# Gathering and dotting listed rows in four equal pieces per group of tiles

## The diff under test

A group of four tiles is cut into four pieces of nearly equal numbers of chunks (22 chunks give 5, 6, 5, 6). GpSimd and VectorE go piece by piece; a ring of 8 semaphores counts what has landed of each piece. The own rows of a tile are fetched with its first chunk. A chunk waits for the mixing of the tile that held its slot, where before the whole tile's slots had to be free ahead of its first chunk. ScalarE's step on the own rows moves from the beginning of a step to its end.

```diff
-QR, XR, X1R = 5, 5, 5
+QR, XR, X1R, QP = 5, 5, 5, 8
-def gathered(u):
-    return 16 * sum(K_OF[v] + 1 for v in range(u % QR, u + 1, QR))
-def freed_by(u):
-    need = CHUNK0[u + 1] - RING
-    return 0 if need <= 0 else next(v for v in range(NT + 1) if CHUNK0[v] >= need)
+TILE_OF = [u for u in range(NT) for _ in range(K_OF[u])]
+PIECE0 = [CHUNK0[u - u % GROUP] + u % GROUP * (CHUNK0[u - u % GROUP + GROUP] - CHUNK0[u - u % GROUP]) // GROUP for u in range(NT)]
+PIECE0.append(CHUNK0[NT])
+def piece(p):
+    return range(PIECE0[p], PIECE0[p + 1])
+def opens(c):
+    return c == CHUNK0[TILE_OF[c]]
+def opened_in(u):
+    return next(p for p in range(NT) if PIECE0[p + 1] > CHUNK0[u])
+def gathered(p):
+    return 16 * sum(1 + opens(c) for v in range(p % QP, p + 1, QP) for c in piece(v))
...
-                def gather(u):
+                def gather_own(u, p):
                     if u % GROUP == 0:
                         wait(pool, idx_ready, u // GROUP - NG // 2 + 1)
                     wait(pool, dots_done, CHUNK0[max(0, u - QR + 1)])
                     wait(pool, x_ready, u - QR + 1)
                     pool.indirect_dma_start(out=own_src[:, u % QR, :, :]...
-                                            ).then_inc(y_in[u % QR], 16)
-                    wait(pool, mix_done, freed_by(u))
-                    for n in range(K_OF[u]):
-                        pool.indirect_dma_start(out=y_src[:, (CHUNK0[u] + n) % RING, :], out_offset=None, in_=qy_rows,
+                                            ).then_inc(y_in[p % QP], 16)
+                def gather(p):
+                    wait(pool, dots_done, PIECE0[max(0, p - QP + 1)])
+                    for c in piece(p):
+                        u = TILE_OF[c]
+                        n = c - CHUNK0[u]
+                        if opens(c):
+                            gather_own(u, p)
+                        if c >= RING and (c == PIECE0[p] or TILE_OF[c - RING] != TILE_OF[c - RING - 1]):
+                            pool.wait_ge(mix_done, TILE_OF[c - RING] + 1)
+                        pool.indirect_dma_start(out=y_src[:, c % RING, :], out_offset=None, in_=qy_rows,
                                                 in_offset=bass.IndirectOffsetOnAxis(ap=idx[:, u, n:n + 1], axis=0)
-                                                ).then_inc(y_in[u % QR], 16)
+                                                ).then_inc(y_in[p % QP], 16)
...
                 def own_rows(u):
-                    act.wait_ge(y_in[u % QR], gathered(u))
+                    p = opened_in(u)
+                    act.wait_ge(y_in[p % QP], gathered(p))
...
                 for step in range(LAST_STEP):
                     if at(step, TURN_MIX) is not None:
                         leave_mix(step - TURN_MIX)
-                    if at(step, OWN) is not None:
-                        own_rows(step - OWN)
...
                     if at(step, NORM) is not None:
                         norms(step - NORM)
+                    if at(step, OWN) is not None:
+                        own_rows(step - OWN)
...
-                def dots(u):
-                    dve.wait_ge(y_in[u % QR], gathered(u))
-                    for n in range(K_OF[u]):
-                        c = CHUNK0[u] + n
+                def dots(p):
+                    dve.wait_ge(y_in[p % QP], gathered(p))
+                    wait(dve, routed, p - VALUES)
+                    for c in piece(p):
+                        u = TILE_OF[c]
+                        n = c - CHUNK0[u]
                         wait(dve, dots_done, c - JUNK + 1)
-                        if n == 0:
-                            wait(dve, routed, u - VALUES)
```

More of the change, by code:

```diff
@@ L784, in attend_listed @@
         rank_out, rk_in = sem("rank_out1"), sem("rk_in1")
-        y_in, x_ready = [sem(f"y_in{r}") for r in range(QR)], sem("x_ready")
+        y_in, x_ready = [sem(f"y_in{r}") for r in range(QP)], sem("x_ready")
         x1_out, y2t_out = [sem(f"x1_out{r}") for r in range(X1R)], [sem(f"y2t_out{r}") for r in range(2)]
@@ L1066, in routes @@
                     step = min(NT - 1, u + VALUES)
-                    wait(dve, dots_done, CHUNK0[step + 1])
+                    wait(dve, dots_done, PIECE0[step + 1])
                     wait(dve, routed, u)
```

## What the kernel has to compute

```python
x + _L0_gnn_ref(_layernorm(x), adj, ...)      # x: 4096 x 512, adj: 4096 x 4096, about 4 ones per row
    q = y @ W_q.T + b_q;  k = y @ W_k.T + b_k;  v = y @ W_v.T + b_v
    z = (q @ k.T) / sqrt(512) * adj
    z = where(z == 0, -10000, z)
    out = relu(softmax(z, axis=1) @ v)
...
x + _L0_ffn_ref(_layernorm(x), ...)           # a light network for all rows, a heavy one for 512 chosen rows
```

## Where the time went without the edit

| what | value |
|---|---|
| time, median of 3 runs | 1018.88 us (1013.1 to 1019.93) |
| the profiled execution, its time | 1017.46 us |
| its span | 1015.7 us |
| TensorE busy | 692.3 us (68%) |
| VectorE busy | 605.6 us (60%) |
| GpSimd busy | 500.8 us (49%) |
| ScalarE busy | 477.5 us (47%) |
| gathers of listed rows, 160 issues | first at 271.6 us, last at 600.3 us |
| last product with the value weights | begins at 666.2 us |

### One profiled run, no edit

One profiled execution on the slowest core, in us unless ns is written; L12 is line 12 of the kernel. 1 busy time (PEld: TensorE's weight loads), 2 busy tenths in 40 slices (PEclk: granted clock), 3 DMA queues, 4 the chain that ended last, 5 costly groups with the idle time before them and its releaser, 6 DMA issues. The chain is left out here.

```text
span 1015.7 us, 10423 instructions
## 1 busy us (share of the span) xinstructions
PE 692.3 (68%) x3174; PEld 332.5 (33%) x3174; DVE 605.6 (60%) x1668; ACT 477.5 (47%) x710; POOL 500.8 (49%) x453
## 2 busy tenths in 40 slices
PE   6575667568306878098598999944568564538997
PEld 2332333334102333043243444422234241224443
DVE  4998847889554564462876976541537557654411
ACT  4866888679312335063456676641462442202200
POOL 3434566785377774617457740000788884622001
PEclk9677789789757978589799999966788876957999
DMA  9999999999475566728677871226536840211000
GB/s 354 399 410 353 345 378 403 354 410 369 133 241 172 171 189 203 211 92 226 208 252 231 274 231 64 83 93 253 184 127 226 302 143 33 78 47 42 1 11 32
DMA packets 81424, 211.47 MB, mean 208 GB/s; under 512 B 13138, under 2 KB 14162, under 8 KB 80852
## 3 DMA queue, kind: packets, MB, share of 16 engines
q1 hardware_dynamic: 58388, 139.86, 36.9%
q0 software_dynamic: 22976, 70.90, 22.8%
HBM read 167.11 MB, written 43.61 MB: 207 GB/s over the span
## 5 line engine op out<-in xcount | busy, mean ns | idle before, releaser
L834 POOL DMA_INDIRECT y_src<-qytab,idx x160 | 162.1, 1013 | 85.8 <-issue 64.5
L1021 DVE CUSTOM_DVE_ANT_0 dot_junk<-own_src,y_src,rk 128x512 f32<-128x512 f32 x160 | 110.3, 749 | 93.6 <-DMA y_src<-qytab,idx 90.8
L450 DVE FIND_INDEX8 raw<-ones,adj_sb 128x8 uint32<-128x1032 f32 x128 | 154.5, 1226 | 0.0
L867 PE MATMUL u_bank<-y_src,diag 128*128 128x512 f32 x320 | 147.1, 607 | 4.2 <-ACT diag L929 4.2
L885 PE MATMUL o_bank<-wv,mix_t 128*128 128x512 f16 x384 | 102.3, 423 | 67.9 <-DVE mix_t L1053 67.9
L559 ACT ACTIVATE counted_junk<-adj_sb 128x4096 f16<-128x4096 uint32 x32 | 115.9, 3621 | 14.3 <-DMA adj_sb<-in_adj 14.3
L680 PE MATMUL ps_q<-m_hl,y_t 128*128 128x512 f16 x384 | 105.9, 416 | 12.5 <-ACT q L576 6.6
L384 POOL TENSOR_SCALAR y<-xg,mv,rstd 128x512 f32<-128x512 f32 x32 | 66.9, 2091 | 34.4 <-DMA qytab<-y 33.6
L867 PEld LDWEIGHTS u_bank<-y_src,diag 128*128 128x128 f32 x320 | 59.6, 194 | 69.1 <-issue 68.0
L885 PEld LDWEIGHTS o_bank<-wv,mix_t 128*128 128x128 f16 x384 | 38.2, 106 | 123.0 <-DVE mix_t L1053 70.8
L1785 PE MATMUL ps_o<-w2l_hl,light_g_hl 128*128 128x512 f16 x192 | 56.7, 442 | 16.9 <-DVE res L1631 9.4
(11 more groups left out here) (336 smaller groups left out, 1386.3 us busy)
## 6 DMA issues: line engine op xcount, KB each, us to landing
adj_sb<-in_adj SPq DMA_DIRECT2D x32, 2048.0 KB, 11.9
xg<-in_x SPq DMA_DIRECT2D x8, 1024.0 KB, 13.9
qytab<-y SPq DMA_DIRECT2D x32, 256.0 KB, 11.5
qytab<-q SPq DMA_DIRECT2D x32, 256.0 KB, 11.2
x1tab<-x SPq DMA_DIRECT2D x32, 256.0 KB, 3.3
y2ttab<-y_t SPq DMA_DIRECT2D x32, 256.0 KB, 2.0
y_in_t<-y2ttab SPq DMA_DIRECT2D x8, 1024.0 KB, 8.2
res<-x1tab SPq DMA_DIRECT2D x8, 1024.0 KB, 6.3
```

What stands on the lines that cost most here:

```text
L450: last = dve.max_index(raw[:, t // GROUP % 2, t % GROUP, r * FIRST:(r + 1) * FIRST], ones8[:, :], adj_sb[:, t % ADJ, r, :])
L834: pool.indirect_dma_start(out=y_src[:, (CHUNK0[u] + n) % RING, :], out_offset=None, in_=qy_rows, in_offset=bass.IndirectOffsetOnAxis(ap=id ...
L867: pe.matmul(u_bank[b][:, :], diag[:, (CHUNK0[u] + n) % DIAGS, :], y_src[:, (CHUNK0[u] + n) % RING, :], start=(n == 0), stop=False, skip_gr ...
L1021: dve.tensor_tensor_reduce(out=dot_junk[:, c % JUNK], in0=own_src[:, u % QR, 0], in1=y_src[:, c % RING], scale=1.0, scalar=rk[:, TILES[u], ...
```

## A guess before measuring

No engine was taken as full mid-stage; waits between engines bound it. GpSimd's stops (37.4 us) and TensorE's idle time (41.7 us) each gave about 40 us, of which 36 were taken: 983 us, range 964 to 1004.

## On the chip

The edit saved 3.7% of the run time.

The changed kernel takes 978.09 us (median of 4 runs, 976.61 to 981.69) beside 1017.57 us for the kernel before (4 runs, 1013.1 to 1019.93). The ratio is 0.9627, with a 95% interval of 0.9587 to 0.9667: 39.5 us less.

The account below looks back on a forecast made before the run.

Parts of the forecast that it names:

- Step 1: Gather, dot and mix stage: VectorE's in-order dots await whole tiles, delaying the low half; TensorE waits 66.6 us, once 26.9.
- Step 2: Same stage: GpSimd's stops of 10.20, 9.56 and 17.60 us, from whole-tile slot waits and halted mixing, can be saved: 37.4 us.
- Step 3: Same stage: GpSimd's stops (37.4 us) and TensorE's idle time (41.7 us) both give about 40 us; 36 taken, all on path.
- The other side: ScalarE's late own-row step stops GpSimd some 10 us at five later groups; about 1030 us; slower by over 1%: 0.05.

## Looking back

### Why the prediction was right

**The cause.** The gain of 39.5 us (1017.57 to 978.09 us) comes mainly from one wait, TensorE's for the low half of the mix. VectorE forms that half behind a step's dots, and those behind the wait for the rows. Before, at the first tile of 16 rows, VectorE waited 22.96 us for the rows, dotted them for 10.8 us, and TensorE idled 26.94 us behind it, 14.6 of them while the rows were still missing (406.2 to 420.8 us) and 10.8 during the dots. With three to six rows to wait for and dot in every step, and rows that come sooner, TensorE's waits for the low half sum to 29.5 us in place of 66.6, and none is longer than 5.2 us. The runs that separate the parts, each beside 1014.84 us for the kernel before:

| kernel | us | TensorE's wait for the low half, us |
|---|---|---|
| before | 1014.84 | 67.9 |
| finer slot waits alone, tile by tile | 993.55 | 47.8 |
| all of the change but even dots | 999.5 | 50.2 |
| all of the change but the finer slot waits | 983.76 | 30.6 |
| all of the change but ScalarE's move | 976.36 | 28.8 |
| the whole change (measured apart from the others, beside 1017.57 for the kernel before) | 978.09 | 29.5 |

(The waits are those from 268 to 680 us of each profiled execution; on that stretch the kernel before has 67.9 us, on the shorter one used ahead of the prediction 66.6.) The time follows this wait: it falls by 20.1, 17.7, 37.3 and 39.1 us in the four kernels in the middle of the table, and they save 21.3, 15.3, 31.1 and 38.5 us. Of the parts, the pieces (gathers, counts and dots piece by piece) bring the more: 31.1 us with the old slot rule, where the finer slot waits alone bring 21.3. With the finer slot waits there already, and ScalarE's step at its old place, the pieces bring another 17.2 us (993.55 to 976.36); the finer slot waits, with the pieces there already, bring about 5 to 7.

**Step 1, VectorE's order of work holds TensorE up.** This was the prediction's main step, and it holds. The Trainium skill says in "TensorE: Matmul & The Clock Gate", section "Architectural detail: the array is 16× 32×32, not 1× 128×128", that VectorE's queue is strictly first in, first out. The traces agree: the high half, from which the low half is formed, was there at 400.71 us, and VectorE stood idle until 420.78, yet the low half is formed at 432.35 us, 0.7 us after the last of the 16 dots ended, although TensorE had nothing else to do from 406 us on.

**Step 2, GpSimd's three stops of 10.20, 9.56 and 17.60 us go away.** They do. The prediction named two reasons, that a whole tile's slots had to be free and that the mixing stood still. For the stop of 9.56 us neither is right: it ended 0.78 us after ScalarE's step on the own rows, and ScalarE had stood 30.81 us for a result of VectorE that comes behind the 16 dots. So it too goes back to the dots, by another way. For the other two the standstill weighs more than the slot rule. With the old slot rule put back into the changed kernel, the stop of 17.60 us did not return and the one of 10.20 came back as 6.51; with the finer rule put into the kernel before, GpSimd still stopped for 10.23 us (ScalarE's step) and 14.00 us (a slot) a little later. GpSimd waits for mixing, mixing for the low half, the low half for the dots and the dots for GpSimd's gathers, so that each part of the change loosens the same ring. This is why the parts do not add up: the finer slot waits alone save 21.3 us, the pieces with the old slot rule 31.1, both together 38.5 (with ScalarE's step at its old place).

**Step 3, the sum of about 40 us, of which 36 were taken.** It came close, in part by luck. One estimate was TensorE's 41.7 idle us between 400 and 500 us. There the idle time fell to 8.1 us, by 33.6, so some of it did stay, as the prediction allowed for. Over the whole stage, TensorE was busy 289.7 of 363 us before (304 to 667 us) and 285.4 of 322 us after (304 to 626 us): 36.7 us less idle time and 4.3 us less work. The second goes with the clock, which the prediction had left inside its sum: the mean granted clock over these stretches rises from 0.89 to 0.95. After the gap of 26.94 us twelve products took 4.93 us, at a granted clock of 0.53, near the lower level of 1.2 GHz; they took 2.76 us at 1.00, the full 2.4 GHz, where no gap lies before them. The Trainium skill, "TensorE: Matmul & The Clock Gate", section "What's actually happening", has the array at 1.2 GHz when it was idle and at 2.4 GHz when busy. These rows agree with that.

The other estimate was the 37.4 us of GpSimd's three stops ahead of 455 us, taken as gone with nothing in their place and none counted behind them. From 380 to 610 us GpSimd in fact stops over 1 us in seven places before, 59.0 us in all, and in seven places after, 23.8 us: 35.2 us less. The three did go, but behind 449 us seven stops with 23.8 us stand where four with 21.7 us stood before. 983 us were forecast and 978.09 measured.

**The other side, ScalarE's own-row step behind work that waits for TensorE.** The prediction feared that this step, moved to the end of ScalarE's work, would stop GpSimd's next gather of own rows for 10 us in each of five groups. It does stop GpSimd in five places, but for 13.9 us in all (2.41, 3.78, 2.38, 1.74 and 3.59), not 50, and with the step put back at the beginning for 3.25 us in two. The time does not show it: with the step put back the kernel takes 976.36 us, no measurable difference, and VectorE's waits for rows sum to 49.2 us there and to 51.0 in the changed kernel. So the mechanism was real, its size was not. With uneven dots it grows: where VectorE dots whole tiles again, GpSimd stops 41.1 us for this step.

**What is left open.** How much of the gain of the pieces is the even number of dots alone is not shown. With gathers in pieces and dots by tile the kernel took 999.5 us, but behind its first tile of 16 rows TensorE waited 6.23 us, not 26.94, though all 16 dots stood in front of the low half; the rest of its loss lies in many shorter waits, beside 41.1 us of GpSimd's stops for ScalarE's late step. That kernel with ScalarE's step at the beginning was not run. Nor was the kernel before with the low half moved ahead of the dots in VectorE's order, which would test the main step by itself. The finer slot waits on top of the pieces are worth about 5 to 7 us by the medians (983.76 us without them, 978.09 and 976.36 with them), with intervals that overlap.

### What to carry to other kernels

Where engines go through the same steps in order and one engine feeds another, a step that holds an uneven share of work blocks what stands behind it in the queue, however idle the engines are on average; look for the longest single wait of the engine that is fed, and read what the feeding engine did in that time. Cutting the work into equal pieces per step then did more here than letting slots free one by one: 983.76 us with pieces and the old slot rule, 993.55 with the finer slot waits and whole tiles. And when several engines wait for each other in a ring, the stops of one (17.60 us here) can be an echo of another's standstill, so that savings measured one by one (21.3 and 31.1 us) must not be added (38.5 us together). Where an instruction waits for two things, the releaser that a view names can be the wrong one; the counts that the program waits for, and when each was reached, tell which it was.

### What the runs showed that was not expected

With the gathers and semaphore counts of the change, but dots by tile, the kernel was 6 us slower than with the finer slot waits alone (999.5 against 993.55 us). The trace points to ScalarE's own-row step, which the first has at the end of ScalarE's work and the second at the beginning: GpSimd stops 41.1 us for it in seven places in the first, the longest 8.84 us, and 13.4 us in three places in the second, the longest 10.23. That this step makes the 6 us is not shown, since the two kernels differ in the counts too. The view puts most of these stops down to VectorE's dots; what it names is the last event before the stop ended, not the one that the gather had waited for.
